# Experts gather their rows and add results by accumulating transfers, with VectorE's routing work placed otherwise

**Trace summary.** One profiled execution on the slowest core, in us unless ns is written; L12 is line 12 of the kernel. 1 busy time (PEld: TensorE's weight loads), 2 busy tenths in 40 slices (PEclk: granted clock), 3 DMA queues, 4 the chain that ended last, 5 costly groups with the idle time before them and its releaser, 6 DMA issues. The chain is left out here.

```text
span 2359.4 us, 33910 instructions
## 1 busy us (share of the span) xinstructions
PE 1785.7 (76%) x11633; PEld 1166.6 (49%) x11633; DVE 1575.8 (67%) x2440; ACT 840.9 (36%) x1414; POOL 972.1 (41%) x782
## 2 busy tenths in 40 slices
PE   1788868986898783036545899898989888888778
PEld 1233333332333332015524777777767777777622
DVE  4667677758767645012147888888888888898432
ACT  0255534532454351010013444444444444433222
POOL 3000006400720360640266777667777776762000
PEclk8699977976997596566557999999999999999977
DMA  3403002210310000024310000000000000000000
GB/s 92 101 1 97 21 1 86 48 22 1 77 42 1 1 2 0 0 52 116 112 32 3 2 2 1 2 1 1 1 2 2 1 1 1 1 1 1 4 18 18
DMA packets 71435, 57.21 MB, mean 24 GB/s; under 512 B 38635, under 2 KB 62894, under 8 KB 68962
## 3 DMA queue, kind: packets, MB, share of 16 engines
q1 hardware_dynamic: 54114, 48.46, 7.9%
q0 software_dynamic: 17152, 6.55, 1.4%
HBM read 52.51 MB, written 31.46 MB: 36 GB/s over the span
## 5 line engine op out<-in xcount | busy, mean ns | idle before, releaser
L314 POOL DMA_INDIRECT x_slots<-xe,slot_idx x256 | 251.3, 982 | 749.9 <-issue 421.1
L510 ACT ACTIVATE probs<-psS 128x512 f32<-128x512 f32 (+3 forms) x768 | 351.7, 492 | 427.5 <-PE psS L429 276.4
L550 DVE TENSOR_REDUCE row_max<-psD 128x1 f32<-128x128 f32 (+7 forms) x512 | 369.3, 753 | 163.9 <-PE psD L349 158.1
L1023 POOL TENSOR_TENSOR feat<-feat,den 128x2048 f32<-128x2048 f32 x64 | 232.0, 3626 | 215.0 <-DVE den L1317 214.4
L348 PE MATMUL psD<-k_stack,q_stack 72*128 72x512 bf16 (+3 forms) x768 | 245.8, 379 | 92.2 <-DVE row_max L550 66.3
L999 POOL DMA_INDIRECT rows<-y_slots,idx x256 | 258.7, 1011 | 100.4 <-issue 72.0
L426 PE MATMUL psS<-q_stack,k_stack 73*128 73x512 bf16 (+3 forms) x768 | 268.9, 366 | 11.6 <-ACT probs L510 4.6
L1158 PE MATMUL psD<-v,atT 128*128 128x128 f32 x1024 | 196.7, 284 | 48.7 <-DVEq L1309 45.9
L1158 PEld LDWEIGHTS psD<-v,atT 128*128 128x128 f32 x1024 | 157.5, 198 | 69.9 <-DVEq L1309 51.6
L441 PE MATMUL psO<-probs,v_aug 128*32 128x512 f32 (+3 forms) x1536 | 189.4, 570 | 0.0
L1209 ACT ACTIVATE feat<-feat 128x2048 f32<-128x2048 f32 x64 | 122.5, 1913 | 146.8 <-DVEq L1310 146.4
(11 more groups left out here) (204 smaller groups left out, 3141.6 us busy)
## 6 DMA issues: line engine op xcount, KB each, us to landing
q_stack<-q_parts SPq DMA_DIRECT2D x48, 192.0 KB
k_stack<-k_parts SPq DMA_DIRECT2D x48, 192.0 KB
x_slots<-xe,slot_idx POOLq DMA_INDIRECT x256
rows<-y_slots,idx POOLq DMA_INDIRECT x256, 2.2
q_parts<-parts SPq DMA_DIRECT2D x4, 768.0 KB, 3.5
k_parts<-parts SPq DMA_DIRECT2D x4, 768.0 KB
wg<-in_L_ffn_w_gate SPq DMA_DIRECT2D x16, 192.0 KB, 3.6
wu<-in_L_ffn_w_up SPq DMA_DIRECT2D x16, 192.0 KB, 4.1
```

What stands on the lines that cost most here:

```text
L314: nc.gpsimd.indirect_dma_start(out=x_slots, out_offset=bass.IndirectOffsetOnAxis(ap=slot_idx[:, t * TOPK + r:t * TOPK + r + 1], axis=0), i ...
L510: nc.scalar.activation(probs[:, n % 2, j, 0:w], psS[:, (S_.pos - 1) % 3, 0:w], ACT.Exp, scale=SCALE).then_inc(exp_done, 1)
L550: d_done(nc.vector.reduce_max(row_max[:, i:i + 1], ps[:, 0:(qt + 1) * P], AX))
L1023: nc.gpsimd.tensor_tensor(f, f, den[:, t % 2, s].unsqueeze(2).broadcast_to([P, 2 * H1, FD]), ALU.mult).then_inc(scaled, 1)
```

**Old kernel.**

- median of three runs: 2365.85 us (2365.76 to 2373.65)
- the profiled execution: its time, its span: 2361.07 us, 2359.4 us
- TensorE busy: 1785.7 us (76%)
- VectorE busy: 1575.8 us (67%)
- GpSimd busy: 972.1 us (41%)
- scatters to `x_slots` (L314): 256 of 982 ns, 251.3 us
- gathers from `y_slots` (L999): 256 of 1011 ns, 258.7 us
- moved by all transfers: 57.21 MB

**Computes.**

```python
x = x + attention(layernorm(x))            # 16 heads of 8, causal
x = x + moe(layernorm(x))
x = x + linear_attention(layernorm(x))     # 16 heads of 64, softmax features, cumulative sums
x = x + ffn(layernorm(x))

def moe(x):                                # T = 4096 tokens, E = 64, K = 8, C = 64 slots
    probs = softmax(x @ router_w.T)
    topk_w, topk_ids = top_k(probs, K)
    topk_w = topk_w / sum(topk_w)
    pos = position of the pair (token, expert) among its expert's pairs, in token order
    valid = pos < C                        # later tokens of a full expert are dropped
    xb[e, pos] = x[token]
    y = (silu(xb @ w_gate) * (xb @ w_up)) @ w_down
    routed[token] = sum over its valid pairs of topk_w * y[e, pos]
    return routed + silu(x @ sg) * (x @ su) @ ws_down
```

**Change tried.** The two slot arrays go. Each normed row is stored once, together with the token's 64 gates, in `x_rows`. VectorE no longer counts: on 128 partitions (64 experts times two halves of a batch) it keeps the 64 earliest tokens of each expert by eight rounds of "eight largest, then replace them" per batch, and at the end merges the halves and turns the list into `slot_row`, 64 token numbers per expert. Each expert gathers its rows by one indirect transfer; the result is weighed by the gate on VectorE and added to the tokens' rows by one indirect accumulating transfer. Four arrays `y_sums` take these in turn, and are zeroed in the first batch. Stage 3 reads each tile's four rows by plain loads and adds them. The tables AFTER and BEFORE put the side work at every second step of three head groups. The loops over batches and rounds are unrolled.

```diff
-    x_slots = nc.dram_tensor("x_slots", (SLOTS, D), F32, kind="Internal").ap()
-    y_slots = nc.dram_tensor("y_slots", (SLOTS, D), F32, kind="Internal").ap()
+    NACC = 4
+    x_rows = nc.dram_tensor("x_rows", (T + CAP, D + E), F32, kind="Internal").ap()
+    y_sums = [nc.dram_tensor(f"y_sums{a}", (T + CAP, D), F32, kind="Internal").ap() for a in range(NACC)]
...
-            AFTER = {(0, 2): ["wvT"], (0, 3): ["wo", "stats"], (0, 4): ["root"], (0, 5): ["norm"], (0, 6): ["xeT"],
-                     (0, 7): ["logits"], (0, 8): ["exp"], (0, 9): ["top"], (0, 10): ["count"], (0, 11): ["slots"],
-                     (1, 0): ["gate", "gate"], (1, 1): ["gate", "gate"], (1, 2): ["gate", "gate"],
-                     (1, 3): ["gate", "gate", "index"]}
-            BEFORE = {(1, 4): ["stats"], (1, 5): ["root"], (1, 6): ["norm"], (1, 7): ["xT"], (1, 8): ["q"], (1, 9): ["k"],
-                      (1, 10): ["v0"], (1, 11): ["v1"]}
+            AFTER = {(0, 1): ["wvT"], (0, 2): ["wo"], (0, 3): ["stats"], (0, 5): ["root"], (0, 7): ["norm"], (0, 8): ["xeT"],
+                     (0, 9): ["logits"], (0, 10): ["exp"], (1, 0): ["top"], (1, 2): ["keys"]}
+            AFTER.update({(2, 4 + n): ["pick"] for n in range(CAP // 8)})
+            BEFORE = {(1, 1): ["stats"], (1, 3): ["root"], (1, 5): ["norm"], (1, 7): ["xT"], (1, 8): ["q"], (1, 10): ["k"],
+                      (2, 0): ["v0"], (2, 2): ["v1"]}
...
             def batches(eng, begin, batch, tallies):
 
                 begin()
-                batch(0, True, False)
-                with eng.Fori(1, B - 1) as b:
-                    for c, per in tallies:
-                        c.enter(b - 1, per)
-                    batch(b, False, False)
-                    for c, per in tallies:
-                        c.leave(B - 2, per)
-                batch(B - 1, False, True)
-
+                for b in range(B):
+                    batch(b, b == 0, b == B - 1)
+
+            LAST = ["merge", "slot"]
...
+                    def zero_sums(a):
+                        for c in range(T // S):
+                            sp.dma_start(y_sums[a][c * S:(c + 1) * S].rearrange("(t p) d -> p t d", p=P), xe[:, :, 0:D]
+                                         ).then_inc(zero_out, 16)
+                        sp.dma_start(y_sums[a][T:T + CAP], xe[0:CAP, 0, 0:D]).then_inc(zero_out, 16)
+
+                    def send_rows(b):
+                        sp.wait_ge(xe_ready, b + 1)
+                        sp.dma_start(x_rows[b * S:(b + 1) * S].rearrange("(t p) d -> p t d", p=P), xe[:]).then_inc(xe_out, 16)
...
+                        if first:
+                            zero_sums(1)
+                        else:
+                            send_rows(b - 1)
                         send_max(b, 2)
+                        if first:
+                            zero_sums(2)
+                            zero_sums(3)
+                            sp.wait_ge(zero_out, 16 * (1 + NACC * (B + 1)))
+                            sp.sem_inc(xe_free, 1)
...
-                    with pool.Fori(0, B) as b:
-                        pool.wait_ge(idx_ready, b + 1)
-                        pool.sem_inc(passed["pool"], 1)
-                        for t in range(NT):
-                            for r in range(TOPK):
-                                nc.gpsimd.indirect_dma_start(
-                                    out=x_slots, out_offset=bass.IndirectOffsetOnAxis(
-                                        ap=slot_idx[:, t * TOPK + r:t * TOPK + r + 1], axis=0),
-                                    in_=xe[:, t, :], in_offset=None, bounds_check=SLOTS - 1,
-                                    oob_is_err=False).then_inc(scattered, 16)
-                        pool.wait_ge(scattered, (b + 1) * (NT * TOPK * 16))
-                        pool.sem_inc(passed["pool"], 1)
-                        nc.gpsimd.memset(pool_mark[:], 0.0).then_inc(xe_free, 1)
...
-                            dep(nc.vector.tensor_scalar(chosen[:], left[:], 0.0, None, ALU.is_lt))
-                            dep(nc.vector.tensor_copy(chosenB[:], chosen[:]))
-                            for t in range(NT):
-                                dep(nc.vector.tensor_tensor(seen[:, t + 1, :], seen[:, t, :], chosenB[:, t, :], ALU.add))
+                            dep(nc.vector.tensor_scalar(chosen[:].rearrange("p t m e -> p m t e"),
+                                                        left[:].rearrange("p (m t) e -> p m t e", m=2), 0.0, None, ALU.is_lt))
                             dve.sem_inc(pe_input, 1)
                             dep(nc.vector.reduce_sum(tsum[:], top[:], AX))
                             dep(nc.vector.reciprocal(tsum[:], tsum[:]))
-                            dep(nc.vector.tensor_tensor(gates[:], ex[:], over(tsum[:]), ALU.mult))
-                        elif kind == "count":
-
+                            nc.vector.tensor_tensor(xe[:, :, D:D + E], ex[:], over(tsum[:]), ALU.mult).then_inc(xe_ready, 1)
+                        elif kind == "keys":
+
+                            picked[0] = 0
                             ps = d_get()
-                            cnt = ps[:, 0:NT * E].rearrange("p (t e) -> p t e", e=E)
-                            dep(nc.vector.scalar_tensor_tensor(chosen[:], cnt, float(CAP), chosen[:], ALU.is_lt, ALU.mult))
-                            dep(nc.vector.tensor_tensor(slot[:], cnt, slot_base[:].unsqueeze(1).broadcast_to([P, NT, E]),
-                                                        ALU.add))
+                            nc.vector.tensor_copy(keys[:, 0, 0:CAP], first_keys[:])
+                            dep(nc.vector.scalar_tensor_tensor(keys[:, 0, CAP:CAP + HALF], rank[:], float(T - b * S), ps[:, 0:HALF],
+                                                               ALU.add, ALU.mult))
                             dve.sem_inc(d_free, 1)
-                            dep(nc.vector.tensor_tensor(slot[:], slot[:], chosen[:], ALU.mult))
-                        elif kind == "slots":
-                            dep(nc.vector.tensor_tensor(gates[:], gates[:], chosen[:], ALU.mult))
-                            dep_alone(nc.vector.tensor_copy(seen[:, 0, :], seen[:, NT, :]))
-                            for t in range(NT):
-                                last = nc.vector.max(top_slot[:, t, :], slot[:, t, :])
-                            dep(last)
-                            gates_found[0] = 0
-                        elif kind == "gate":
-
-                            r = gates_found[0]
-                            gates_found[0] += 1
-                            gate_b = gate_all[:, bass.ds(b * NT * TOPK, NT * TOPK)].rearrange("p (t r) -> p t r", r=TOPK)
-                            dep(nc.vector.tensor_tensor(same[:], slot[:], over(top_slot[:, :, r]), ALU.is_equal))
-                            dep(nc.vector.tensor_tensor(same[:], same[:], gates[:], ALU.mult))
-                            dep(nc.vector.reduce_sum(gate_b[:, :, r], same[:], AX))
-                        elif kind == "index":
-
-                            dep(nc.vector.tensor_scalar(none_slot[:], top_slot[:], 0.0, float(2 * SLOTS + 1),
-                                                        ALU.is_equal, ALU.mult))
-                            dep(nc.vector.scalar_tensor_tensor(slot_idx[:].rearrange("p (t r) -> p t r", r=TOPK), top_slot[:],
-                                                               -1.0, none_slot[:], ALU.add, ALU.add))
-                            nc.vector.tensor_copy(slot_all[:, bass.ds(b * NT * TOPK, NT * TOPK)], slot_idx[:]
-                                                  ).then_inc(idx_ready, 1)
+                        elif kind == "pick":
+
+                            r = picked[0]
+                            picked[0] += 1
+                            eight = first_keys[:, r * 8:(r + 1) * 8]
+                            dep(nc.vector.max(eight, keys[:, r % 2, :]))
+                            if picked[0] < CAP // 8:
+                                dep(nc.vector.match_replace(keys[:, (r + 1) % 2, :], eight, keys[:, r % 2, :], 0.0))
+                        elif kind == "merge":
+
+                            dve.sem_inc(keys_ready, 1)
+                            dep(nc.vector.tensor_copy(both[:, 0, 0:CAP], first_keys[0:E, :]))
+                            dve.wait_ge(keys_moved, 16)
+                            for r in range(CAP // 8):
+                                eight = slot_key[:, r * 8:(r + 1) * 8]
+                                dep(nc.vector.max(eight, both[:, r % 2, :]))
+                                if r + 1 < CAP // 8:
+                                    dep(nc.vector.match_replace(both[:, (r + 1) % 2, :], eight, both[:, r % 2, :], 0.0))
+                            dve.sem_inc(pe_input, 1)
+                        elif kind == "slot":
+
+                            ps = d_get()
```

(133 more changed lines are left out.)

82 lines of the change are left out of this document (24 added, 58 removed).

**Effect.** Slower: a run takes 2.1% more time than it did.

The changed kernel takes 2415.64 us (median of four runs, 2409.9 to 2428.29), the kernel before 2365.81 us beside it. The ratio is 1.021 with a 95% interval of 1.017 to 1.025: the change made the kernel slower by 50 us. The ratios of the experiments are to further executions of the kernel before, which took 2360.8 to 2379.9 us; a slow one of 4313 us is left out.

What follows compares the result with a forecast made beforehand. The change was taken to act at four places, each bounded by something else: 2365.85 - 86 - 3 + 84 - 9 - 6 - 8 - 15 = about 2323 us, with a range of 2270 to 2370.

Steps and rivals of the forecast that it cites:

- The term for the experts: Expert rounds: a loop of issues 35, landing 2, computing 14, together 51 us instead of 27.5; in all plus 84 us.
- the price of one transfer: Experts, GpSimd's issue: 1.1 us per transfer with half the scatters' rows, so 35 us for 16 accumulating transfers and 16 gathers.
- The end of the stage: Experts' end: the last 16 adds with their landing add 20 us, less 6 for the slot writes they replace.
- The way to the slower side that was named: Experts: late landings on the same array set the pace, rounds about 80 us, kernel about 2420; slower by over 0.5%: 0.10.
- Removing the scatters: Routing hand-off: the 64 scatters GpSimd issues after the last batch's routing, other engines idle, vanish: minus 86 us.
- the ranking in place of counting: Routing hand-off: ranking costs VectorE about as much as the counting and gates it replaces: minus 3 us.
- Layer 1's earlier start: Layer 1's first tile: four plain loads come faster, but the projection weights then bind: minus 9 us.
- The term for layer 1: Layer 1, bounded by VectorE: GpSimd's relief gives some contention back, minus 6 us; unrolling gives minus 8 us.
- unrolling: Layer 1: unrolled loops remove gaps at loop edges of 3.43 us: minus 8 us.
- Attention: Attention: spreading removes TensorE's 14.8 us of waits in three places for VectorE's chain ahead of the counts: minus 15 us.
- zeroing four arrays: First batch: zeroing four token arrays in place of one slot array may delay its transfers; counted as nothing.

**Why the prediction was wrong.**

The forecast was 2323 us, faster by 43 us; the kernel takes 2415.6 us, slower by 50 us. Times of stretches below are those of the two profiled executions.

**The main cause** is that GpSimd issues every indirect transfer of the experts in the path of the expert loop: 16 accumulating transfers of 1.71 us and 16 gathers of about 1.3 us in turn, 48 us in every round, between one round's results and the next round's rows. A round of four groups took 64.8 us instead of 27.5, and the expert stage grew by 145 us, where 84 were forecast. With the accumulating transfers left out the kernel took 2312.9 us; with them in place but issued behind the next round's gathers it took 2365.5 us, as long as before the change. So the adds cost over 100 us, and their place in GpSimd's order about half of that.

**The term for the experts was mis-sized**, and its mechanism right. The prediction made a round a loop of issuing (35 us), landing (2) and computing (14) and put it at 51 us; it is 64.8. Landing and computing came near the forecast, at 2.3 and 14.6 us; issuing took 47.9 us. The step that failed is the price of one transfer: 1.1 us, between half and all of a 128-row scatter's 1.3 us, because these have 64 rows. A gather took 1.26 to 1.31 us and an accumulating transfer 1.71. With 32 rows instead of 64 an accumulating transfer still held GpSimd for 1.32 us instead of 1.42, so rows hardly count; and accumulating adds 0.5 us to each, since with plain writes in their place it was 0.92 us (one run each). Three rounds came to 109 us more than before instead of 70. The end of the stage came to 32 us more instead of 14: 16 last adds of 1.71 us, and then a drain of GpSimd's queue of 10.5 us, which was 1.4 us before and which the forecast put at nothing. The first groups took 4 us more.

**The way to the slower side that was named** (a wait for the landing of the add before it on the same array sets the pace, over 2 us per issue, 80 us a round, 2420 us) came near to the time by luck: its mechanism did not occur. Within a round the trace has 0.30 us of idle time ahead of each issue, as between any two, and with the gathers issued ahead of the adds a round took 47.8 us, which is GpSimd's bare issue time.

**Removing the scatters** was forecast as 86 us and gave 86.2; the ranking in place of counting was forecast as 3 us and gave 3.3. **Layer 1's earlier start** was forecast as 9 us and gave 7.6.

**The term for layer 1 had the wrong sign.** The forecast was that less work on GpSimd gives VectorE some contention back, 6 us, and unrolling 8 us more. The layer took 19.7 us more. In one place VectorE did gain, and more than forecast: its 64 scalings of the features took 120.6 us instead of 151.7, now that GpSimd no longer weighs gathered rows beside them (that this is the reason was not tested by a run). It lost more in another place, which the forecast did not see. GpSimd, rid of its gathers, starts its multiply of 3.62 us as soon as VectorE's sums are done, and VectorE's very next instruction with two operands in SBUF, an addition of 0.3 us, stands still until that multiply is over: 3.56 us, in 28 of the 32 tiles. Before, the gathers held the multiply back by 5 us and the addition slipped through, except in two tiles, where it took 3.56 and 3.55 us too. The Trainium skill states this rule in "SBUF — State Buffer", section "Who interferes with whom": an instruction of VectorE with two SBUF inputs contends with one of GpSimd that reads SBUF, over a pair of ports that the section calls an exclusive lock. The traces agree: the addition ended 0.14 us after the multiply, while a product of 128x512 elements with one operand in PSUM took 0.69 us in the middle of another such multiply, as long as without one (a product of 96x512 in the shared expert, 0.69 us), and the addition with two SBUF operands beside GpSimd's issuing of gathers took 0.34 us. With the addition put ahead of the sums that release the multiply it took 0.29 us, and the layer 1016.7 us, 11 less than before the change, where the forecast had 14; the kernel took 2391.1 us. Even so the relief itself gave nothing: a tile took 30.1 us against 30.0 before the change, as VectorE then waited for TensorE's scores.

The two gaps of 3.2 and 3.4 us at loop edges, 6.7 us of the 8 that unrolling was to give, did go: in the changed kernel the tiles at the same places take 31.2 us like their neighbours.

**Attention** was forecast 15 us faster and was 9.9 us faster in the profile. TensorE's three waits of 14.8 us in all, which were to go, are gone, but between 260 and 880 us of the span its wait for VectorE's copies of attention's results grew from 19.9 to 31.4 us. The first batch took 13.8 us more, the two middle ones 5.3 us less and the last 19.3 us less. The first batch's last head group took 44.9 us instead of 37.6. TensorE's granted clock there was 1.00 before, the upper level of 2.4 GHz throughout; after, it fell to 0.50, that is 1.2 GHz, from about 253 to 270 us of the span, after a stretch in which TensorE was about nine tenths busy (17.8 us from 230 to 250), and came to 0.81 on average. This term can't be judged closely: in the seven profiles that share this code VectorE's first product in the shared expert began between 934.4 and 951.2 us. Whether zeroing four arrays costs the first batch anything was not tested.

With both causes taken away, the gathers issued first and the addition ahead of the sums, the kernel took 2330.1 us, near the 2323 us of the forecast. That does not bear the forecast out: its rounds of 47.7 us come near the 51 forecast because computing runs beside issuing, not because an issue is cheap, and both edits are ones that the change did not have.

**What to carry to other kernels.**

Count indirect transfers by number, at GpSimd's issue time for each, and write down what stands ahead of the next stage's input in GpSimd's order: loads that someone waits for go before stores that nobody waits for. When GpSimd is relieved, ask which instruction of VectorE it will now start beside: here the relief made an addition of 0.3 us stand for 3.56.

**What the runs showed of the hardware that was not expected.**

- An indirect transfer holds GpSimd for about 0.98 us as a gather of 64 rows, 0.98 us as a scatter of 128 rows, 0.92 us as a plain write of 64 rows and 1.42 us with accumulation (1.32 us with 32 rows), and 0.30 us pass before the next one.
- GpSimd's drain at the end of a block took 10.50 us after 128 indirect transfers (with accumulating and with plain writes, with 64 and with 32 rows in them, all alike) and 5.28 us after 64 gathers. In the kernel before it took 2.52 us at the end of a block whose loop body had issued 64 scatters in each of four passes, so the number of transfers alone doesn't explain it. What sets its length was not tested.
- Accumulating transfers on four arrays in turn, 1.71 us apart, never kept the next one on the same array waiting: they landed 2.8 to 5.6 us after their issue, and the next on the same array came 6.8 us later at the earliest.
